# 32 expert blocks ahead of the last routing, a second result buffer, and sums one turn later

### What is the reference?

```python
x = L0_attn_x                                        # 8 x 512 x 256
mod = (_silu(L0_c) @ L0_wmod).reshape(8, 6, 1, -1)
sa, ca, ga, sb, cb, gb = (mod[:, i] for i in range(6))
ga = (2 * (ga >= 0) - 1) * jnp.maximum(jnp.abs(ga), 0.25)      # gb likewise
h = _layernorm(x) * (1 + ca) + sa
x = x + ga * attention(h)
h = _layernorm(x) * (1 + cb) + sb
probs = softmax(h @ router_w.T);  rw, sel = top_k(probs, 4);  rw = rw / rw.sum()
ffn = sum over e of  (rw where sel == e) * ((silu(h @ gate_w[e].T) * (h @ up_w[e].T)) @ down_w[e].T)
x = x + gb * ffn
```

### What was edited?

The first blocks become 32 (two turns), taken from the first four batches. Results of blocks 16 to 31 go to a buffer of their own, `ye_once`, with their own destination columns and semaphore. In the first turn each link of the last batch's routing is followed by one block, and its layer norm's statistics are taken before the routing of the batch ahead of it; the table of the other blocks is made inside the second turn. The gate rows are loaded before the wait for the last scatter. The sums of a batch are read one turn later; the last batch is loaded by two queues, and summed and stored one tile of 128 tokens at a time.

```diff
-FIRST = 16
-EARLY = 3
+FIRST = 32
+EARLY = 4
-LAG = 3
+LAG = 4
...
+        ye_once = view(rows_mem, 0, TURN, D)
+        res_last = view(rows_mem, 2 * PAIR * TOP_K * D + 5 * PAIR * D, NC, D)
...
+        def once(i):
+            return isinstance(i, int) and TURN <= i < 2 * TURN
+        def last_tile(s, c):
+            return weighted[(NC * s + c) * P * TOP_K:(NC * s + c + 1) * P * TOP_K, :].rearrange("(p k) f -> p (k f)", k=TOP_K)
+        def finish_tiles(eng, tiles):
+            flat = out.rearrange("b t f -> (b t) f")
+            s = NB - 1
+            for k in range(TURN):
+                eng.wait_ge(y_stored[k], 16 * (NTURN - 1))
+            for c in tiles:
+                eng.wait_ge(halves_ready, NC * (s - 1) + c + 1)
+                eng.dma_start(yk[:, c // PAIR, c % PAIR, :], last_tile(s, c)).then_inc(tile_loaded[c], 16)
+            for c in tiles:
+                eng.wait_ge(tile_ready, c + 1)
+                eng.dma_start(flat[(NC * s + c) * P:(NC * s + c + 1) * P, :], res_last[:, c, :])\
+                    .then_inc(tile_stored[tiles[0]], 16)
+            eng.wait_ge(tile_stored[tiles[0]], 16 * len(tiles))
 
         def feed_blocks(sp):
...
             turn(0)
+            turn(1)
+            sp.wait_ge(table_ready, 4)
+            sp.dma_start(gb_sb[:, :, :], mod_rows[:, 4 * D:5 * D].partition_broadcast(P)).then_inc(gb_loaded, 16)
             for par in range(2):
                 sp.wait_ge(scattered[par], 16 + 16 * NC * TOP_K * NB // 2)
-            sp.wait_ge(table_ready, 4)
-            sp.dma_start(gb_sb[:, :, :], mod_rows[:, 4 * D:5 * D].partition_broadcast(P)).then_inc(gb_loaded, 16)
-            with sp.Fori(1, NTURN) as j:
+            with sp.Fori(2, NTURN) as j:
                 turn(j)
+            finish_tiles(sp, (0, 2))
 
         def scatter_blocks(pool):
...
+                    at = q + TURN if once(TURN * j + q) else q
...
-                        in_=ye[:, q, :], in_offset=None, bounds_check=N * TOP_K - 1, oob_is_err=False)\
-                        .then_inc(y_stored[q], 16)
+                        in_=(ye if at == q else ye_once)[:, q, :], in_offset=None,
+                        bounds_check=N * TOP_K - 1, oob_is_err=False)\
+                        .then_inc(y_stored[q] if at == q else y_once_stored, 16)
...
         def move_blocks(dve, first_turn, block_table, copy_table):
...
-                    wait(dve, y_stored[q], 16 * j)
-                    dve.tensor_scalar(dest[:, q:q + 1], ...
+                    at = q + TURN if once(i) else q
+                    if at == q:
+                        wait(dve, y_stored[q], 16 * (j - 1))
+                    elif q == 0:
+                        dve.wait_ge(scattered[0], 16 + 16 * NC * TOP_K * NB // 2)
+                    dve.tensor_scalar(dest[:, at:at + 1], ...
...
+            def combine_last(c):
+                x_tile = x_all[:, NC * (NB - 1) + c, :]
+                y2, r = ysum2[:, c % PAIR, :], res_last[:, c, :]
+                last.begin(c)
+                dve.wait_ge(tile_loaded[c], 16)
+                last.then(dve.tensor_tensor(ysum[:, c % PAIR, :], yk[:, c // PAIR, c % PAIR, 0:2 * D],
+                                            yk[:, c // PAIR, c % PAIR, 2 * D:4 * D], ALU.add))
+                last.then(dve.tensor_tensor(y2, ysum[:, c % PAIR, 0:D], ysum[:, c % PAIR, D:2 * D], ALU.add))
+                last.then(dve.tensor_tensor(r, y2, gb_sb[:, NB - 1, :], ALU.mult))
+                dve.tensor_tensor(r, r, x_tile, ALU.add).then_inc(tile_ready, 1)
+                last.end()
...
+            for j in (1, 2, 3, 4):
                 for q in range(TURN):
                     step(TURN * j + q, j, q)
+                    if j == 1 and q == 5:
+                        block_table()
+                    if j == 1 and q == 11:
+                        copy_table()
...
+            # sums(s, q): batch s's ten parts at q = 8 to 15 (ahead: q = 0 to 14), turn LAG + s
-            for s in (NB - 2, NB - 1):
-                for m in range(2):
-                    for part in range(PAIR + 3):
-                        combine(s, m, part)
+            for m in range(2):
+                for part in range(PAIR + 3):
+                    combine(NB - 2, m, part)
+            for c in range(NC):
+                combine_last(c)
...
+            # ScalarE, turn j >= LAG + 1: at q = 3 wait for the results of turn j - 2, load at q = 3 to 6
+                if q == 3:
+                    results_stored(j - 2)
+                if 3 <= q < 3 + NC:
+                    load_tile(s, q - 3)
+                if q == 13:
+                    store(s, 0)
...
-            for k in range(TURN):
-                act.wait_ge(y_stored[k], 16 * NTURN)
+            store(NB - 3, 1)
+            results_stored(NTURN - 2)
             for c in range(NC):
-                load_tile(NB - 1, c)
-            for s in (NB - 2, NB - 1):
-                for m in range(2):
-                    store(s, m)
+                load_tile(NB - 2, c)
             for m in range(2):
-                act.wait_ge(out_stored[m], 16 * NB)
+                store(NB - 2, m)
+            finish_tiles(act, (1, 3))
...
                 def first_turn(step):          # VectorE
...
-                    spread_after(s)
                     dve.wait_ge(table_ready, 2)
                     step(0, 0, 0)
+                    modulate_after(s, j, par)
                     step(1, 0, 1)
-                    scale_after(s)
+                    shift_after(s, j, par)
                     for q in (2, 3, 4):
                         step(q, 0, q)
-                    modulate_after(s, j, par)
-                    shift_after(s, j, par)
+                    copy_logitsT(s)
                     step(5, 0, 5)
-                    step(6, 0, 6)
-                    copy_logitsT(s)
-                    step(7, 0, 7)
                     copy_logits(s)
                     top_experts(s, par)
-                    step(8, 0, 8)
-                    step(9, 0, 9)
+                    step(6, 0, 6)
                     places(s, par)
-                    for q in range(10, 14):
+                    for q in range(7, TURN):
                         step(q, 0, q)
-                    block_table()
-                    step(14, 0, 14)
-                    step(15, 0, 15)
-                    copy_table()
```

More of the change, by code:

```diff
@@ L169, in build @@
         hhT = view(shared, inner_at + 4 * I, 2, P)[0:I]
-        dest = view(shared, inner_at + 4 * I + 2 * P, TURN, dt=I32)
+        dest = view(shared, inner_at + 4 * I + 2 * P, 2 * TURN, dt=I32)
         ye = view(shared, ye_at, TURN, D)
@@ L191, in build @@
         res = view(rows_mem, 2 * PAIR * TOP_K * D + 3 * PAIR * D, 2, PAIR, D)
+        ye_once = view(rows_mem, 0, TURN, D)
+        res_last = view(rows_mem, 2 * PAIR * TOP_K * D + 5 * PAIR * D, NC, D)
+        assert 2 * PAIR * TOP_K * D + 5 * PAIR * D + NC * D <= 2 * NC * TOP_K * ROW and TURN * D <= NC * TOP_K * ROW
         after_mem = sa("after_mem", [P, KT * T + NC * D])
@@ L260, in build @@
         xn_flat = xn[:, :, :].rearrange("p c f -> p (c f)")
[L261 to L265, removed]
+        NF = NE + E
+        f_counts = xn_flat[:, 0:NF]
+        f_blocks_i = xn_flat[:, NF:2 * NF + E].bitcast(I32)
+        f_passed = xn_flat[:, NF:NF + NE]
+        f_blocks = xn_flat[:, 2 * NF + E:3 * NF + 2 * E]
+        f_ends = xn_flat[:, 3 * NF + 2 * E:4 * NF + E + 1]
+        f_ones, f_ahead, f_step = (xn_flat[:, at:at + NE] for at in (680, 808, 680))
         f_one = xn_flat[:, 960:964]
         f_int = xn_flat[:, 964:965].bitcast(I32)
+        assert 4 * NF + E + 1 <= 680 and 808 + NE <= 960
         squares = xn[:, :, :].rearrange("p c (h f) -> p (c h) f", h=H)
@@ L376, in build @@
         y_stored = [sem(f"y_stored{i}") for i in range(TURN)]
+        y_once_stored = sem("y_once_stored")
+        tile_loaded = [sem(f"tile_loaded{i}") for i in range(NC)]
+        tile_ready = sem("tile_ready")
+        dve_tile = sem("dve_tile")
+        tile_stored = [sem(f"tile_stored{i}") for i in range(2)]
         g_loaded = [sem(f"g_loaded{i}") for i in range(2)]
@@ L459, in turn, with move_blocks @@
                         out=weighted,
-                        out_offset=bass.IndirectOffsetOnAxis(ap=dest[:, q:q + 1].bitcast(U32), axis=0),
-                        in_=ye[:, q, :], in_offset=None, bounds_check=N * TOP_K - 1, oob_is_err=False)\
-                        .then_inc(y_stored[q], 16)
+                        out_offset=bass.IndirectOffsetOnAxis(ap=dest[:, at:at + 1].bitcast(U32), axis=0),
+                        in_=(ye if at == q else ye_once)[:, q, :], in_offset=None,
+                        bounds_check=N * TOP_K - 1, oob_is_err=False)\
+                        .then_inc(y_stored[q] if at == q else y_once_stored, 16)
             turn(0)
-            with pool.Fori(1, NTURN) as j:
+            turn(1)
+            with pool.Fori(2, NTURN) as j:
                 turn(j)
```

(191 more changed lines are left out.)

### What did one profiled run look like?

One profiled execution on the slowest core, in us unless ns is written; L12 is line 12 of the kernel. 1 busy time (PEld: TensorE's weight loads), 2 busy tenths in 40 slices (PEclk: granted clock), 3 DMA queues, 4 the chain that ended last, 5 costly groups with the idle time before them and its releaser, 6 DMA issues.

```text
span 567.9 us, 12834 instructions
## 1 busy us (share of the span) xinstructions
PE 461.7 (81%) x2716; PEld 368.9 (65%) x2717; DVE 388.8 (68%) x1412; ACT 297.5 (52%) x951; POOL 328.4 (58%) x330
## 2 busy tenths in 40 slices
PE   4899998979898988367643699999989999999940
PEld 3367666656666666265532598897878878788830
DVE  4437789867989887877582255555757776777764
ACT  1273776845776757434720266565545555565620
POOL 2002205778477777477557777665647574766640
PEclk9979999989999989777986699999989999999975
DMA  7396122535163313854423765668768795967635
GB/s 254 96 274 187 57 89 77 215 87 221 34 234 120 142 67 113 218 161 162 133 73 108 243 196 182 194 202 281 259 237 270 246 315 183 331 197 244 203 104 175
DMA packets 60694, 101.94 MB, mean 180 GB/s; under 512 B 10731, under 2 KB 44536, under 8 KB 60208
## 3 DMA queue, kind: packets, MB, share of 16 engines
q1 hardware_dynamic: 37808, 46.71, 28.3%
q0 software_dynamic: 13888, 33.85, 16.5%
q10 hardware_dynamic: 8960, 20.97, 10.6%
HBM read 59.21 MB, written 46.47 MB: 186 GB/s over the span
## 4 chain that ended last, share of the span: by engine, by line
PE 44%; DVE 16%; DMA 13%; issue 11%; POOL 7%; ACT 5%; SPq 1%; POOLq 1%; ACTq 1%; DVEq 0%
PE bank L609 12%; DMA shared<-routed_rows 8%; PE bank L622 7%; PE bank L1022 5%; POOL routed_rows L784 5%; PE bank L600 4%; PE bank L1055 3%; ACT shared L877 2%; POOL weighted_rows L458 2%; PE bank L618 2%; DMA weighted_rows<-shared 2%; PE bank L1002 2%; PE bank L982 2%; DVE stats L1461 2%; DMA out<-rows_mem 1%
## 5 line engine op out<-in xcount | busy, mean ns | idle before, releaser
L458 POOL DMA_INDIRECT weighted_rows<-shared x160 | 159.2, 995 | 81.0 <-issue 54.2
L784 POOL DMA_INDIRECT routed_rows<-rows_mem,slot_u x128 | 131.8, 1030 | 49.5 <-issue 48.9
L609 PE MATMUL bank<-gu_sb,shared 128*128 x640 | 137.3, 338 | 19.8 <-DVE shared L474 18.3
L609 PEld LDWEIGHTS bank<-gu_sb,shared 128*128 128x128 f32 x640 | 103.5, 195 | 24.7 <-issue 23.1
L622 PE MATMUL bank<-shared 96*128 x320 | 98.6, 390 | 0.0
L535 ACT ACTIVATE shared<-bank 128x96 f32<-128x96 f32 x160 | 40.0, 250 | 110.2 <-PE bank L609 107.1
L474 DVE COPY shared<-bank 128x256 f32<-128x256 f32 x160 | 67.4, 421 | 40.2 <-PE bank L600 39.6
L545 ACT ACTIVATE shared<-bank,shared 128x256 f32<-128x256 f32 x160 | 75.7, 473 | 23.1 <-PE bank L622 6.0
L482 DVE TENSOR_TENSOR shared<-bank,shared 128x96 f32<-128x96 f32 x160 | 41.2, 257 | 58.7 <-ACT shared L535 54.2
L600 PE MATMUL bank<-ident,shared 128*128 128x128 f32 x320 | 63.7, 281 | 17.4 <-DMA shared<-routed_rows 17.3
L600 PEld LDWEIGHTS bank<-ident,shared 128*128 128x128 f32 x320 | 44.7, 145 | 37.5 <-issue 16.2
(11 more groups left out here) (207 smaller groups left out, 768.6 us busy)
## 6 DMA issues: line engine op xcount, KB each, us to landing
shared<-routed_rows SPq DMA_DIRECT2D x160, 129.0 KB
rows_mem<-weighted_rows ACTq DMA_DIRECT2D x32, 512.0 KB
routed_rows<-rows_mem SPq DMA_DIRECT2D x1, 4128.0 KB, 24.2
x_all<-in_x SPq DMA_DIRECT2D x8, 512.0 KB, 6.2
out<-rows_mem ACTq DMA_DIRECT2D x16, 256.0 KB, 2.6
gu_sb<-in_gu SPq DMA_DIRECT2D x4, 960.0 KB, 9.0
shared<-in_dw SPq DMA_DIRECT2D x2, 1536.0 KB, 12.6
weighted_rows<-shared POOLq DMA_INDIRECT x160
```

The lines of the kernel that those rows point to most:

```text
L458: pool.indirect_dma_start(out=weighted, out_offset=bass.IndirectOffsetOnAxis(ap=dest[:, q:q + 1].bitcast(U32), axis=0), in_=ye[:, q, :], i ...
L609: ins = pe.matmul(bank[2 + p1][:, 0:2 * I], xeT[:, p1, kt, :], gu_sb[:, bass.ds(known[q - 1 + FETCH], 1), kt * 2 * I:(kt + 1) * 2 * I] .re ...
L784: pool.indirect_dma_start(out=routed, out_offset=bass.IndirectOffsetOnAxis(ap=slot_u[:, par, u:u + 1], axis=0), in_=rows[:, par, c, k, :], ...
```

### How fast was the old version?

| what | value |
|---|---|
| time, median of 3 runs | 566.83 us (565.77 to 568.78) |
| the profiled execution's own time | 569.65 us |
| its span | 567.9 us |
| TensorE busy | 461.7 us (81%) |
| VectorE busy | 388.8 us (68%) |
| GpSimd busy | 328.4 us (58%) |
| ScalarE busy | 297.5 us (52%) |
| mean granted TensorE clock | 0.922 |

### Did it help?

Run time went up by 1.0%.

The changed kernel takes 574.66 us (median of 20 runs, 567.29 to 579.8), the kernel before 567.06 us beside it (562.93 to 573.85). Runs more than 1.5% above the fastest of their kernel count as slow, seven of the changed kernel's 20 with the profiled one among them, and all ratios here leave such runs out: 1.0105, 95% interval 1.0075 to 1.0134. The change is slower by about 1%, some 6 us. The profiled execution took 579.8 us, 5 above the median, with a span of 578.0 us. A second trace of the same kernel, taken with the experiments, has 570.18 us and a span of 567.6 us, so both stand in the table, which cuts the spans into stages. The two differ by 10 us, 4 of them ahead of the first block, so a few us between single traces mean little. A turn is taken to begin when VectorE moves its first block, and the end begins when the last result is scaled.

A forecast was written before the change was run, and what follows sets the result against it. The prediction took the kernel to be bound, where the change acts, by a wait before TensorE's next block, with GpSimd the next limit. It summed 566.8 - 16 (second turn) - 3 (end) = 548 us, range 535 to 561.

The forecast's parts named there:

- 16 us gained at the second turn: At the first blocks: 16 more blocks fill the wait before TensorE's next block, about 13 us, plus 3 us net.
- the 13 that were forecast for it: TensorE's wait behind the first 16 blocks (scatter, gate rows, slow block load) goes: 316.94 less 304.01, about 13 us.
- the gate rows leave the path: Before the block behind the first ones: the gate rows' load no longer delays it; part of 3 us net.
- 3 were taken: First turns: gate rows off the path and earlier routing links, against blocks stalling one another, 3 us net.
- the block table still holds it: Before the block behind the first ones: the table's arithmetic on VectorE stays in line, merely later, so only the wait goes.
- GpSimd doesn't bind: Result scatters: at 1.33 us each they could end near 517, TensorE near 526, leaving about 9 us.
- The way to slower that was named: Result scatters: GpSimd keeps 1.50 us a block, transfers pacing it; results end near 544, total 570 us; slower 0.05.
- 566.8 - 16 - 3: Whole kernel: 566.8 us less 16 at the first blocks and 3 at the end, giving 548 us.
- 3 us saved at the end: After the last result: tile by tile with two queues saves perhaps 7, less the batch before the last loaded there; 3 net.
- The 26 us that were read as the end before: Kernel before: from the last scaled result, taken at 541.54, to the span's end at 567.9, with a 7.9 us store inside.

### Why was the prediction wrong?

The change was forecast at 548 us, in a range of 535 to 561, and came out at 574.66 against 567.06 (medians of all runs; the ratio above is 1.0105). The main cause: the new summing, with a batch's loads in a burst early in the turn and the load of batch 6 behind the last block, costs 2.6% or some 15 us, more than the 32 first blocks gain. With the summing of before put back alone the kernel took 557.1 us, 0.984 of the kernel before.

**16 us gained at the second turn: the right mechanism, a smaller size.** The first two turns fell from 83.5 us to 72.5 and 69.6 in two traces, 11 to 14 us. TensorE's wait for the block behind the first ones fell from 11.57 us to 2.71 and 2.58, so 9 us of the 13 that were forecast for it went: the first 32 blocks hide the scatter. The part that failed said that the gate rows leave the path. They are issued behind the table's copy, which now comes as late as block 27 (323.66 us), so block 32's load still follows them and takes 5.94 us. TensorE's other waits in these turns fell by some 5 us, where 3 were taken; the block table still holds it for 9 us, as forecast.

**GpSimd doesn't bind: right.** Its waiting for ScalarE's results grew from 26.8 to 42.5 us. The way to slower that was named was GpSimd keeping 1.50 us a block because the transfers pace it, for 570 us. GpSimd did take 1.56 us a block (160 in 303.6 to 553.3 us), but because it waited for the blocks: without that waiting it is 1.30. That this time came near is luck.

**The sum "566.8 - 16 - 3" held no term for the turns in between: this step failed.** Reading the results later was taken as free. Turns 5 to 9 took 15 to 16 us longer than before. The change moved four loads of 512 KB from after blocks 8, 9, 11 and 12 of a turn to after blocks 3, 4, 5 and 6. With them after blocks 3, 5, 7 and 9, and nothing else changed, the kernel took 565.84 us, a ratio of 1.0006; turns 6 to 9 took 103.8 us where the change took 110.5 and 113.2 in two traces, and TensorE's waiting for block loads in turns 6 to 8 fell from 8.3 to 2.0 us. With the old summing turns 6 to 9 took 100.2, so some 3 us of them stay open.

What the burst delays are the loads of the blocks. By the semaphore that tells TensorE of it, a block's load lands some 2.0 us after its issue in a quiet turn. In turns 6 to 8 it takes up to 7.8 us behind the burst and up to 5.9 with the loads spaced; 12 of 48 loads take more than 5.2 us with the burst and 3 with the spacing. That is the lead of a quiet turn: a load is issued 5.2 us before VectorE moves its block, which is what the eight buffers that SyncE fills allow. The loads leave from ScalarE and the blocks from SyncE, and yet one delays the other: the DMA share was 1.01 in turn 5's first burst. The Trainium skill, "DMA: Bandwidth & Descriptors", section "Issuing engines are not separate DMA queues", says that transfers run on the same 16 engines and interleave, whichever engine started them; these landings agree. Landing times don't explain all of it: in the kernel before they reach 6.7 us in these turns, 11 of 48 take more than 5.2, and yet TensorE waits for block loads only 2.8 us. So the place of the loads in the turn counts too, and why wasn't tested.

Turn 5, which sums batches 0 and 1 together, takes 32 us where the kernel before takes 27. Summing batch 0 a turn earlier brought it to 27.1 us, but turns 2 to 4 took 3 to 5 us more and the time stayed at 574.31. Turns 2 to 5 together took 101.9 us then, against 107.8 and 102.2 in the two traces of the change. So the doubled turn moves the work of a batch more than it adds any; how much of it is net wasn't settled.

**3 us saved at the end: wrong in sign.** The end grew from 21.5 us to 27. The 26 us that were read as the end before began at 541.54, where the chain leaves ScalarE; the last result was scaled at 546.39. The load of batch 6 behind the last block was seen, but not priced: it takes 5.4 us before the first sum, and ScalarE's load for the last batch, which waits behind the store of those sums, 5 us more. With batch 6 loaded in the last turn the end took 20.1 us and the kernel 566.51, a ratio of 0.998 where the change beside it had 1.012. The sums by tile are not the cost: with the old summing and the tile-wise end it took 20.3 us.

The two repairs, timed apart, give 1.0 and 1.4 of the 2.6%; together they were not run.

### What carries over to other kernels?

When a change moves transfers that are off the path, price them against what shares the DMA engines with them: a prefetch has to cover the landing time under that load, here up to 7.8 us and not 2.0. Space bulk loads out rather than let them leave together; here that alone gave back 1.0%. A sum or load that is shifted later has to end somewhere; look at what it adds behind the last block, where nothing hides it.

### What did the runs show of the hardware?

A block load of 129 KB landed 2.0 us after its issue in a quiet turn, up to 7.8 us after it in turns 6 to 8 and 9.07 us in turn 5 of the slower trace, behind loads of 512 KB from another engine's queue. TensorE waited three times between 407.39 and 412.65 us in that trace (1.38, 0.78 and 0.90 us). Its granted clock was 0.72 in the 6 us from 412 on, that is partly at 1.2 GHz, and the first four matmuls of a block took 1.39 us where they take 0.65 at 2.4 GHz: such waits cost more than their own length.
